# First attention: the loop over head groups runs seven times, and the eighth group is written out without the work for a ninth

### What does this kernel compute?

```python
def _L0_xattn_ref(hidden_states, key_value_states, attention_mask, position_bias, ln_weight, w_q, w_k, w_v, w_out):
    B, LQ, LK, D, H, DH = (2, 128, 128, 512, 32, 128)      # here 8 sequences of 128 tokens
    x = _rmsnorm(hidden_states, ln_weight)
    h_q = (x @ w_q.T).reshape(b, lq, H, DH)
    h_k = (key_value_states @ w_k.T).reshape(b, lk, H, DH)
    h_v = (key_value_states @ w_v.T).reshape(b, lk, H, DH)
    score = jnp.einsum('bqhd,bkhd->bhqk', h_q, h_k) + position_bias[None]
    score = jax.nn.softmax(jnp.where(m, score, -jnp.inf), axis=-1)
    attn = jnp.einsum('bhqk,bkhd->bqhd', jnp.where(m, score, 0.0), h_v).reshape(b, lq, H * DH)
    return hidden_states + attn @ w_out.T
...
x = x + tanh(g_xattn[0]) * _L0_xattn_ref(_layernorm(x), ctx_4096, ...)   # 32 heads: the stage that is changed
x = x + tanh(g_ffn[0]) * _L0_ffn_ref(_layernorm(x), w1, w2, w3)          # weights go through NF4 quantisation first
x = x + tanh(g_xattn[1]) * _L1_xattn_ref(...)
x = x + tanh(g_ffn[1]) * _L1_ffn_ref(...)
```

### What was edited?

`over_groups` runs the body in a loop for groups 0 to 6 and once more, as code of its own, for group 7. In that copy every step for a ninth group is absent: the loads of its weights, their splits on GpSimd (6 of 16), its four projections on TensorE, and the four copies of these on ScalarE. The waits of the copy count without them, and the second pair's first four output products take the banks that the first pair's last four left.

```diff
+LAST = GROUPS - 1
+SPLITS_LAST = [(m, i) for m, i in SPLITS if m != "v" and i < GH]
+
+def over_groups(eng, body):
+    with eng.Fori(0, LAST) as g:
+        body(g)
+    body(LAST)
+
+def is_last(g):
+    return isinstance(g, int) and g == LAST
...
+    def split_done(g, m, i):
+        if is_last(g):
+            return (LAST + 1) * N_SP + split_at_last[m, i] + 1
+        return nth(N_SP, g, split_at[m, i])
+
+    def bank_done(g, n):
+        skipped = 4 if is_last(g) and n > pj_at["k", GH, 1] else 0
+        return nth(N_PJ, g, n) - skipped
...
-            with sp.Fori(0, GROUPS) as g:
+            def group(g):
...
-                load_v(g, 0)
-                load_v(g, 1)
+                if not is_last(g):
+                    load_v(g, 0)
+                if not is_last(g):
+                    load_v(g, 1)
...
-                load_qk(g, GH)
-                load_v(g, 2)
-                load_v(g, 3)
+                if not is_last(g):
+                    load_qk(g, GH)
...
-            with pool.Fori(0, GROUPS) as g:
-                for n, (m, i) in enumerate(SPLITS):
+            def group(g):
+                for n, (m, i) in enumerate(SPLITS_LAST if is_last(g) else SPLITS):
...
-                evacuate("q", GH, 0, g)
+                if not is_last(g):
+                    evacuate("q", GH, 0, g)
                 nf4_signs(2)
-                evacuate("q", GH, 1, g)
+                if not is_last(g):
+                    evacuate("q", GH, 1, g)
                 nf4_signs(1)
                 copy_probT(3)
-                evacuate("k", GH, 0, g)
+                if not is_last(g):
+                    evacuate("k", GH, 0, g)
                 nf4_signs(1)
                 attn_high(3)
-                evacuate("k", GH, 1, g)
+                if not is_last(g):
+                    evacuate("k", GH, 1, g)
...
-                was = PJ_USES[n - 4]
+                was = PJ_USES[n - (8 if is_last(g) and m == "o" and h == 1 and j < 4 else 4)]
...
-                project("q", GH, 0, g)
-                project("q", GH, 1, g)
+                if not is_last(g):
+                    project("q", GH, 0, g)
+                if not is_last(g):
+                    project("q", GH, 1, g)
                 transpose_probs(3)
-                project("k", GH, 0, g)
+                if not is_last(g):
+                    project("k", GH, 0, g)
                 weigh_values(3)
-                project("k", GH, 1, g)
+                if not is_last(g):
+                    project("k", GH, 1, g)
                 for t in range(NB):
                     project_out(1, t)
+
+            over_groups(pe, group)
```

More of the change, by code:

```diff
@@ L487, in attention0_phase @@
     split_at = {u: n for n, u in enumerate(SPLITS)}
+    split_at_last = {u: n for n, u in enumerate(SPLITS_LAST)}
+    def split_done(g, m, i):
[5 more added lines that the diff above has]
+        return nth(N_PJ, g, n) - skipped
     half = lambda j: slice(j * HALF, (j + 1) * HALF)
@@ L531, in load_qk @@
             def load_qk(g, h):
-                sp.wait_ge(s_wlo, nth(N_SP, g, split_at["k", h - 2] if h > 2 else split_at["k", h + 2] - N_SP))
+                if h > 2:
+                    sp.wait_ge(s_wlo, split_done(g, "k", h - 2))
+                else:
+                    sp.wait_ge(s_wlo, nth(N_SP, g, split_at["k", h + 2] - N_SP))
                 sp.dma_start(raw_qk[:, h % 2, :, :].rearrange("p m n -> p (m n)"), wqk0[g * GH + h]).then_inc(s_raw_qk[h % 2], 16)
             def load_o(g, h):
-                sp.wait_ge(s_wlo, nth(N_SP, g, split_at["o", h - 2] if h >= 2 else split_at["o", h + 2] - N_SP))
+                if h >= 2:
+                    sp.wait_ge(s_wlo, split_done(g, "o", h - 2))
+                else:
+                    sp.wait_ge(s_wlo, nth(N_SP, g, split_at["o", h + 2] - N_SP))
                 sp.dma_start(raw_o[:, h % 2, :], wo0[g * GH + h]).then_inc(s_raw_o[h % 2], 16)
@@ L562, in _ @@
                 load_o(g, 3)
-                load_qk(g, GH)
-                load_v(g, 2)
-                load_v(g, 3)
+                if not is_last(g):
+                    load_qk(g, GH)
+                if not is_last(g):
+                    load_v(g, 2)
+                if not is_last(g):
+                    load_v(g, 3)
+            over_groups(sp, group)
             sp.wait_ge(s_ktwice, 16 * 4)
@@ L578, in split @@
                     reader, count = (pj_at[m, i - 1, 1] if i > 1 else pj_at[m, GH, 1] - N_PJ), g * 32 + 16 * (i // 2 + 1)
-                pool.wait_ge(s_pj, nth(N_PJ, g, reader))
+                pool.wait_ge(s_pj, bank_done(g, reader))
                 pool.wait_ge(arrived, count)
@@ L582, in split @@
                 pool.tensor_copy(dst, src).then_inc(s_whi, 1)
-                pool.wait_ge(s_whi, nth(N_SP, g, split_at[m, i]))
+                pool.wait_ge(s_whi, split_done(g, m, i))
                 pool.sem_inc(s_turn, 1)
@@ L597, in _ @@
                     split(g, m, i)
+            over_groups(pool, group)
         @block.scalar
@@ L624, in _, with group @@
             act.dma_start(M.nf4_dq[:, tail], nraw[:, GH - 1, 0:NFTAIL]).then_inc(s_nout[GH - 1], 16)
-            with act.Fori(0, GROUPS) as g:
+            def group(g):
                 level = [0]
@@ L683, in _ @@
                 nf4_signs(1)
-                evacuate("q", GH, 0, g)
+                if not is_last(g):
+                    evacuate("q", GH, 0, g)
                 nf4_signs(2)
-                evacuate("q", GH, 1, g)
+                if not is_last(g):
+                    evacuate("q", GH, 1, g)
                 nf4_signs(1)
                 copy_probT(3)
-                evacuate("k", GH, 0, g)
+                if not is_last(g):
+                    evacuate("k", GH, 0, g)
                 nf4_signs(1)
                 attn_high(3)
-                evacuate("k", GH, 1, g)
+                if not is_last(g):
+                    evacuate("k", GH, 1, g)
                 nf4_signs(N_NF - level[0])
                 nf4_out(GH - 1)
+            over_groups(act, group)
             for c in range(GH):
@@ L714, in _, with group @@
             dve.wait_ge(s_tlev, NLEV + 1)
-            with dve.Fori(0, GROUPS) as g:
+            def group(g):
                 level = [0]
@@ L768, in add_out @@
                     n = pj_at["o", pair, t]
-                    dve.wait_ge(s_pj, nth(N_PJ, g, n))
+                    dve.wait_ge(s_pj, bank_done(g, n))
                     dve.wait_ge(s_oadd, nth(N_O, g, o_at["o", pair, t] - NB))
@@ L797, in _ @@
                     nf4_levels(2 if t < 2 else 1 if t < NB - 1 else N_NF - level[0])
+            over_groups(dve, group)
         @block.tensor
@@ L822, in project @@
                 if j == 0:
-                    pe.wait_ge(s_wlo, nth(N_SP, g, split_at[m, h]))
+                    pe.wait_ge(s_wlo, split_done(g, m, h))
                 mi = "qk".index(m)
@@ L836, in _, with group @@
             pe.sem_inc(s_pj, N_PJ - PRIOR_PJ - 4)
-            with pe.Fori(0, GROUPS) as g:
+            def group(g):
                 def values(b):
@@ L876, in project_out @@
                     if t == 0:
-                        pe.wait_ge(s_wlo, nth(N_SP, g, split_at["o", 2 * pair + 1]))
+                        pe.wait_ge(s_wlo, split_done(g, "o", 2 * pair + 1))
                     pe.wait_ge(s_alo, nth(2 * GH, g, 2 * (2 * pair + 1) + t // QUAD))
```

### Where does the old version spend its time?

The page is one execution under the profiler, slowest core; times in us unless marked ns, Lnnn a source line. Parts: engine busy times, 40 slices in busy tenths (PEclk is TensorE's granted clock), DMA queues, the critical chain, the costliest instruction groups (busy, mean ns, idle before and its releaser), DMA issues. The chain is left out here.

```text
span 1611.1 us, 25958 instructions
## 1 busy us (share of the span) xinstructions
PE 1498.7 (93%) x7452; PEld 1232.2 (76%) x7484; DVE 1193.7 (74%) x2342; ACT 838.8 (52%) x1949; POOL 449.8 (28%) x425
## 2 busy tenths in 40 slices
PE   4879999999999999999999996999988999699999
PEld 3657887878878888878788885888767788477777
DVE  7588788798888888887997977222554886878843
ACT  5276475575665664764755754231324897133221
POOL 4322332333143243223332420000015554033300
PEclk8899999999999999999999997999999999899999
DMA  4411310301212112103003103120003442133201
GB/s 166 175 38 41 99 46 20 111 33 61 70 52 77 41 46 85 54 25 111 33 27 104 39 7 111 59 76 1 1 9 105 101 97 62 42 112 101 64 14 40
DMA packets 72637, 102.91 MB, mean 64 GB/s; under 512 B 13648, under 2 KB 39632, under 8 KB 72528
## 3 DMA queue, kind: packets, MB, share of 16 engines
q1 hardware_dynamic: 63920, 84.73, 17.0%
q0 software_dynamic: 2560, 8.39, 1.8%
q10 hardware_dynamic: 6080, 8.98, 1.5%
HBM read 86.15 MB, written 13.83 MB: 62 GB/s over the span
## 5 line engine op out<-in xcount | busy, mean ns | idle before, releaser
L202 DVE SCALAR_TENSOR_TENSOR ncode<-nsign,ncode 128x512 f32<-128x512 bf16 (+1 forms) x462 | 373.5, 808 | 60.7 <-ACT nsign L640 29.8
L640 ACT ACTIVATE nsign<-nnorm 128x512 bf16<-128x512 f32 x480 | 285.2, 626 | 69.2 <-DVE ncode L202 62.1
L1624 PE MATMUL pj<-xT_hi,wT_hi 128*128 128x512 f32 x352 | 142.6, 405 | 15.2 <-DVE wT_lo L1528 7.9
L582 POOL CAST qk_hi<-raw_qk 128x512 fp32r<-128x512 f32 x64 | 47.9, 748 | 383.7 <-PE pj L818 369.7
L1626 PE MATMUL pj<-xT_hi,wT_lo 128*128 128x512 f32 x352 | 139.6, 396 | 0.0
L1625 PE MATMUL pj<-xT_lo,wT_hi 128*128 128x512 f32 x352 | 139.1, 395 | 0.0
L648 ACT ACTIVATE prob<-prob,nmax 128x128 f32<-128x128 f32 x256 | 99.3, 389 | 52.1 <-DVE nmax L745 52.1
L816 PE MATMUL pj<-cT_hi,qk_hi 128*128 128x512 f32 x264 | 111.0, 420 | 0.2 <-ACT V L612 0.2
L771 DVE SCALAR_TENSOR_TENSOR acc<-pj,tg,acc 128x512 f32<-128x512 f32 x128 | 93.3, 745 | 21.7 <-PE pj L818 21.7
L816 PE MATMUL pj<-v_hi,cT_hi 128*128 128x512 f32 x256 | 102.7, 401 | 6.5 <-ACT V L612 6.5
L816 PE MATMUL pj<-xT_hi,qk_hi 128*128 128x512 f32 x264 | 105.1, 398 | 2.5 <-POOLq L592 1.8
(11 more groups left out here) (216 smaller groups left out, 3598.3 us busy)
## 6 DMA issues: line engine op xcount, KB each, us to landing
raw_qk<-in_wqk SPq DMA_DIRECT2D x32, 512.0 KB, 4.3
nraw<-in_nf_src POOLq DMA_DIRECT2D x32, 256.0 KB, 4.1
raw_o<-in_wo SPq DMA_DIRECT2D x32, 256.0 KB, 2.7
raw_v<-in_wv SPq DMA_DIRECT2D x32, 256.0 KB, 4.1
nf_dq<-nraw ACTq DMA_DIRECT2D x32, 256.0 KB, 2.2
raw<-nf_dq SPq DMA_DIRECT2D x32, 256.0 KB, 3.2
raw_first<-in_gq SPq DMA_DIRECT2D x18, 256.0 KB, 2.7
k1d_hi<-k_dram SPq DMA_DIRECT2D x32, 128.0 KB, 2.8
```

Of the source, the lines that this page charges most:

```text
L202: return dve.scalar_tensor_tensor(code, sign, float(NF4_CODE[k + 1]), code, op0=ALU.min, op1=ALU.max)
L582: pool.tensor_copy(dst, src).then_inc(s_whi, 1)
L640: act.activation(nsign[:, k % 4, :], nnorm[:, c % 2, :], ACT.Sign, bias=-nf4_threshold(lev)).then_inc(s_nsign, 1)
L1624: pe.matmul(bank, hi, M.xT_hi[:, k, half(j)], start=(k == 0), stop=False)
```

### How long did it take before?

| | before |
|---|---|
| device time, median of three | 1616.21 us (1613.5 to 1616.36) |
| span of the profiled execution | 1611.1 us |
| TensorE matmul busy | 1498.7 us (93%) |
| VectorE busy | 1193.7 us (74%) |
| ScalarE busy | 838.8 us (52%) |
| GpSimd busy | 449.8 us (28%) |

### What was expected?

TensorE was taken to bound the loop until the eighth group's last steps, then VectorE to pace the tail. Of 11.2 us about 6.6 come through, less 0.8 for code fetch and TensorE's restart, giving 1610.4 us, range 1606.5 to 1615.0.

### Faster or slower?

The edit hardly moved the run time (-0.27%).

| | before | after |
|---|---|---|
| device time, median | 1614.84 us (1612.95 to 1619.18, 9 runs) | 1610.81 us (1606.88 to 1615.31, 9 runs) |
| ratio to before | | 0.9973 (95%: 0.996 to 0.9986) |
| span of the profiled execution | 1611.1 us | 1604.8 us |

The account below looks back on a forecast made before the run.

Parts of the forecast that it names:

- the likeliest class of the forecast: Whole kernel: faster by over 0.2%, chance 0.72; within 0.2% had 0.22 and slower 0.06.
- its 5.8 us for the tail: End of the eighth group: 6.6 us come through, less 0.8 us for code fetch and TensorE's restart.
- The four projections on TensorE cover a chain of latencies, so that only part of their 11.2 us comes through.: Eighth group's end: 48 matmuls, 11.2 us, covered the last head's transposes, copy, weighing, high and low part; 6.6 us gained.
- 6.6 us come through, and VectorE's levels take 0.69 us each.: Second pair's first output product: signs come in time, four levels end at 956.5, its sum starts 6.6 us earlier.
- TensorE's pause costs some of 0.8 us.: Eighth group's end: TensorE starting again after a pause shares a 0.8 us deduction with fetching the copied code.
- The feared case, the half level for all 48 matmuls: Last output products: clock halves after about 3 us idle; up to 11.2 us more, loss of 4.6 us, 1620.8 us.
- TensorE bounds the loop, so that only what it loses counts.: Loop until the eighth group's last steps: only TensorE work removed counts, four projections, 11.2 us.
- Fetching the copied code costs part of 0.8 us, and the next phases only move along.: Copied eighth group and after: code fetch shares 0.8 us with TensorE's restart; barrier and later phases just move along.

### Why was the prediction right in its total and only half right in its parts?

The forecast was 1610.4 us, 5.8 less than the 1616.21 us then on record; 1610.81 was measured, with a gain of 4.4 us (ratio 0.9973), and 4.8 us in a second timing (0.9970). That is the likeliest class of the forecast, faster by over 0.2%, though the first interval (0.14% to 0.4%) reaches below it. **The main cause is the dropped work for a ninth group, in two places of nearly equal weight (4.2 us in the tail of the eighth group and 3.7 us ahead of it), and about a third of what it brought, 2.5 us, was given back in the last feed-forward phase.** With the eighth group written out and all work kept the ratio was 1.0008, so the copied code itself gains nothing. That the total came so close is in part luck: the forecast had neither the 3.7 us nor the 2.5 us, which leaves a gain of 1.2 us unforeseen, and its 5.8 us for the tail were 1.6 us too many.

*Tail* means here the stretch from TensorE's first output product of the eighth group to the last output sum on VectorE, *head* the stretch between the first output products of groups 7 and 8.

- *The four projections on TensorE cover a chain of latencies, so that only part of their 11.2 us comes through.* Right. The tail fell from 37.5 us to 32.7 and 33.8 in two traces, and to 33.2 with the projections alone dropped; with the loads and splits alone dropped it stayed at 37.5.
- *6.6 us come through, and VectorE's levels take 0.69 us each.* This term was mis-sized by 1.2 us: with TensorE's pause filled, which takes the clock out, the tail lost 5.4 us. The four levels ahead of the low parts took 3.9 us instead of 2.8, because two of them ran beside the splits of the second pair's output weights on GpSimd. The trace before showed it too: there two levels beside the same splits took 2.41 us, and what followed was a wait for signs, so it cost nothing.
- *TensorE's pause costs some of 0.8 us.* Right in kind; the 0.8 us was not worked out from a row. TensorE stood for 3.74 us ahead of the last eight output products, the granted clock then fell from its full to its half level (0.71 on average in 955 to 960 us, matmuls 0.43 us apart instead of 0.23), and it came back some 3 us later. With 14 unread matmuls in the pause the clock stayed at 1.00 and the tail was 32.1 us: 0.6 and 1.7 us less than in the two traces of the changed kernel. The feared case, the half level for all 48 matmuls, did not come.
- *TensorE bounds the loop, so that only what it loses counts.* Wrong, and this is the step that failed: GpSimd's loads and splits were taken to be off the path. With them alone dropped, which took the loads and the splits away together, the head took 108.1 us; with the copy alone it took 111.9, and 111.8 on average in the loop. The splits slow VectorE's normalisation of the second head (four scalings 2.27 us beside a split, 0.88 without; a 128x4 product 1.07 instead of 0.16), and TensorE waited 1.8 us there for the probabilities; from the last matmul ahead of the transposes to the first behind them it was 3.3 us before and 1.0 after, which is 2.3 of the 3.7 us. The rest is mostly TensorE's clock: behind that wait the granted clock fell in 47 of 68 groups (0.76 on average over the 7 us read there), and these groups took 112.0 to 112.9 us where the others took 110.5 to 110.8; the mean of all, 111.8, lies 1.3 us above a group at full clock. Without the splits there was no wait, and in all six such traces the clock stayed at 1.00. The Trainium skill's page "GPSIMD Engine Reference", under Specifications, says that GpSimd shares its SBUF interfaces with VectorE and lists contention with some VectorE instructions; the 2.27 against 0.88 us agree.
- *Fetching the copied code costs part of 0.8 us, and the next phases only move along.* Too small, and it was looked for in the wrong place. The last feed-forward phase, with unchanged code, took 218.2 to 218.3 us in every trace in which VectorE's program was longer, and 215.8 us in both traces of the kernel before. With VectorE alone copied and no work dropped it was 218.29; with the work dropped and VectorE alone left in its loop it was 215.80, and that kernel ran at 0.9938 of the time before. Of the 2.5 us, about 1.0 come ahead of the last products (0.4 where VectorE pauses for 0.50 us ahead of the phase's loop, 0.36 at the loop's first return, 0.2 at later ones), and 1.5 come at the last products: TensorE's pause ahead of them is 2.57 us in all of these traces, but only behind the longer VectorE program does the clock fall (0.66 against 1.00 in the window that begins there).

Sum by traces: head -3.7, tail -4.2 (mean of two), last phase +2.5, together -5.4 us; timed -4.4 and -4.8. The other timings fit as well: the copy alone +0.1 +2.5 = 2.6 (timed +1.3, interval -0.6 to 3.4); projections alone dropped +0.1 -4.3 +2.5 = -1.7 (timed -2.4); loads and splits alone dropped -3.7 +2.5 = -1.2 (timed -1.6); VectorE not copied -3.4 -4.5 = -7.9 (timed -10, interval -7.1 to -12.9).

What stays open is why the longer VectorE program pauses. The Trainium skill's page "Runtime: NRT & Kernel Launch", section "Instruction fetch mechanics", says that a taken branch whose target lies outside the fetched pages stalls for a fetch; the pause of 0.34 us at the loop return fits that, but no run here moved the code without lengthening it. The pause of 0.50 us ahead of the loop stands in straight code, at no branch. Nor was it shown why the clock falls behind one 2.57 us pause and not behind the other, or behind a wait of 1.8 us in some groups of the loop and not in others.

### What carries over to other kernels?

Work that a mostly idle engine does beside the bound engine is not free when both lean on a third: before you call GpSimd's splits free, compare the rows of a VectorE step with and without a split beside it, and see whether the bound engine waits for that step. When an iteration is peeled off to drop work, look at every phase behind it, also at those with the same code, and peel only the engines that drop something; here VectorE dropped nothing, and its copy cost 2.5 us. A loop whose iterations take two values (110.5 or 112 us) hides gains of a few microseconds from a single trace, so compare an iteration with the mean of many, and look at the granted clock in each. When a stretch is cut in two to place a gain, cut it at a point of the engine that bounds it: cut at a VectorE instruction, 1.1 us of the head's gain looked like a loss in the tail.

### What did the runs show of the hardware that was not expected?

- The granted clock of TensorE fell after a pause of 2.57 us ahead of the last products in the traces with the longer VectorE program and stayed at full level after the same pause in the others: 0.66 against 1.00 in the window behind it, worth 1.5 us.
- In the loop the granted clock behind TensorE's wait for the second head's probabilities (1.8 to 2.7 us) fell in 47 groups and stayed at full level in 21 (waits of 1.8 to 2.2 us): 0.76 against 1.00 over the 7 us read there, and 112.0 to 112.9 against 110.5 to 110.8 us for the group.
- Four VectorE scalings of 128x128 took 2.27 us beside a GpSimd split and 0.88 without; a 128x4 product 1.07 instead of 0.16 us.
- The length of one engine's program ahead of a phase moved that phase from 215.8 to 218.3 us, repeatably: two traces at 215.8 and another without VectorE's copy, eight at 218.2 to 218.3 with it.
